# Weight casts issued in steps of the shared expert's groups, and the last stage's early loads in two halves

**Trace summary.** How to read it: one execution, slowest core, us unless ns; L and a number is a source line. 1 busy time by engine, 2 the same in 40 slices (tenths; PEclk the granted TensorE clock), 3 DMA queues, 4 the chain that set the end, 5 groups by cost and what they waited for, 6 DMA issues and landing times.

```text
span 1566.1 us, 19044 instructions; the slowest of 8 cores (1546.3 to 1566.1 us)
## 1 busy us (share of the span) xinstructions
PE 1186.1 (76%) x6405; PEld 552.3 (35%) x6405; DVE 643.6 (41%) x1252; ACT 520.3 (33%) x568; POOL 247.7 (16%) x270
## 2 busy tenths in 40 slices
PE   0677888697644998339988999999999999995000
PEld 0232333232211443114434555555555555552000
DVE  4147588687866726101111222222222222220688
ACT  1147879679843531001211111121111111120112
POOL 3000000000000010000002333333333333310430
PEclk9799899898865999769999999999999999998555
DMA  9999999999894779996389415263653185139894
GB/s 250 146 108 114 107 113 110 123 117 123 165 148 106 159 159 169 120 122 96 88 208 259 165 46 213 109 220 97 249 220 129 54 343 198 45 143 355 289 318 162
DMA packets 60365, 253.13 MB, mean 162 GB/s; under 512 B 24910, under 2 KB 25294, under 8 KB 52816
## 3 DMA queue, kind: packets, MB, share of 16 engines
q0 software_dynamic: 37712, 168.07, 58.3%
q1 hardware_dynamic: 20256, 79.66, 14.0%
q10 hardware_dynamic: 2304, 4.20, 0.7%
HBM read 536.99 MB, written 110.36 MB: 413 GB/s over the span
## 4 chain that ended last, share of the span: by engine, by line
PE 59%; DVE 11%; DMA 10%; ACT 8%; issue 5%; DVEq 4%; another core or an unknown queue 3%; POOL 0%; ACTq 0%; POOLq 0%; SPq 0%
PE po L740 11%; PE pg L710 11%; PE pu L716 11%; ACT arg L815 4%; PE pg L659 4%; PE psc L510 4%; PE pu L666 4%; DMA wbuf<-wb,idxw 3%; PE po L678 3%; DMA ysh_d<-yo 3%; PE pq L483 3%; PE pq L494 2%; DMA wrtb<-wrt 2%; DVE arg L976 2%
## 5 line engine op out<-in xcount | busy, mean ns | idle before, releaser
L815 ACT ACTIVATE arg<-arg 128x2048 bf16<-128x2048 bf16 x128 | 237.7, 1902 | 47.7 <-DVE arg L976 47.4
L873 ACT ACTIVATE sg<-pg 128x512 bf16<-128x512 f32 x161 | 92.1, 573 | 397.6 <-PE pg L710 292.1
L710 PE MATMUL pg<-wbuf,xT 128*128 128x512 bf16 (+1 forms) x936 | 206.2, 363 | 8.0 <-DMA wbuf<-wb,idxw 6.9
L392 POOL DMA_INDIRECT wbuf<-wb,idxw x148 | 146.3, 989 | 407.9 <-PE pu L716 238.1
L510 PE MATMUL psc<-arg,vspb 128*16 128x512 bf16 x512 | 148.2, 420 | 76.2 <-ACT arg L815 75.9
L716 PE MATMUL pu<-wbuf,xT 128*128 128x512 bf16 (+1 forms) x936 | 205.0, 362 | 0.0
L740 PE MATMUL po<-wbuf,hT 128*128 128x512 bf16 x858 | 194.2, 383 | 11.6 <-DMA wbuf<-wb,idxw 11.6
L1392 DVE TENSOR_TENSOR hb<-sg,pu 128x512 bf16<-128x512 bf16 (+1 forms) x117 | 75.3, 644 | 297.9 <-PE pu L716 297.9
L880 ACT ACTIVATE yo<-po 128x512 f32<-128x512 f32 x110 | 65.4, 598 | 344.9 <-PE po L740 219.0
L976 DVE TENSOR_TENSOR arg<-pjw,qw 128x2048 bf16<-128x2048 bf16 x128 | 154.5, 1223 | 48.4 <-PE psc L510 44.7
L716 PEld LDWEIGHTS pu<-wbuf,xT 128*128 128x128 bf16 x936 | 91.8, 98 | 94.5 <-issue 1.3
(11 more groups left out here) (185 smaller groups left out, 1039.8 us busy)
## 6 DMA issues: line engine op xcount, KB each, us to landing
wb<-wp POOLq DMA_DIRECT2D x12, 2048.0 KB, 163.6
eo_d<-yo SPq DMA_DIRECT2D x39, 512.0 KB, 3.1
wb<-wp POOLq DMA_DIRECT2D x6, 2816.0 KB, 188.4
wbuf<-wp POOLq DMA_DIRECT2D x6, 2048.0 KB, 19.7
wb<-wp POOLq DMA_DIRECT2D x6, 1536.0 KB, 162.4
wbuf<-wp POOLq DMA_DIRECT2D x3, 2816.0 KB, 38.4
x<-x SPq DMA_DIRECT2D x4, 2048.0 KB, 22.8
x_d<-x SPq DMA_DIRECT2D x16, 512.0 KB, 33.9
```

The source lines that it names most:

```text
L392: e.indirect_dma_start(out=wbuf[b][:, PBASE[q]:PBASE[q] + PIECE[q]], out_offset=None, in_=d_wb[q][0:n * 128, :], in_offset=bass.IndirectOf ...
L710: r = e.matmul(pg[n % 2][:, 0:w], xT[j % 2][:, k * 128:(k + 1) * 128], wbuf[buf_of(j)][:, o:o + w], start=(k == 0), stop=(k == HC - 1))
L815: e.activation(arg[n % NARG][:], arg[n % NARG][:], AF.Tanh).then_inc(S["s_tanh"], 1)
```

**Old kernel.**

| | before |
|---|---|
| median of 3 runs | 1574.07 us (1566.5 to 1577.12) |
| the profiled execution's own time | 1567.77 us |
| span of the profiled core (slowest of 8: 1546.3 to 1566.1) | 1566.1 us |
| PE / DVE / ACT / POOL busy | 76% / 41% / 33% / 16% |
| HBM read, written over the span | 536.99 MB, 110.36 MB |

**Computes.**

```python
x = x + _layernorm(attn(_layernorm(x)))       # 16-wide local additive attention
x = x + _layernorm(_moe_forward(_layernorm(x)))

# _moe_forward: H = 1024, E = 8 experts, K = 2, I = 1408
scores = jax.nn.softmax(xf @ w_router.T, axis=-1)
topk_w, topk_idx = jax.lax.top_k(scores, K)
topk_w = topk_w / (topk_w.sum(axis=-1, keepdims=True) + 1e-20)
cw = (jax.nn.one_hot(topk_idx, E, dtype=xf.dtype) * topk_w[..., None]).sum(axis=1)
g = jnp.einsum('th,ehi->tei', xf, wg)
u = jnp.einsum('th,ehi->tei', xf, wu)
eo = jnp.einsum('tei,eih->teh', jax.nn.silu(g) * u, wd)
y = jnp.einsum('te,teh->th', cw, eo)
y = y + jax.nn.silu(xf @ wg_s) * (xf @ wu_s) @ wd_s
```

**Change tried.** Before, all that was left of the casts (the last piece of row 4 and the four of row 5, 5 of 24) was issued right behind `R_FIRST`, as the shared expert's stage began. Now the router's wait and the first three gathers come first; two pieces are issued once `t_u` shows two groups' gate and up done, two more after three groups, and the last behind the cast of `R_LAST`'s last piece. In the last stage, the eight pairs of early loads (`ysh` and `x2`) were issued after block 36's eviction; now four are issued after block 37's, when the last block's weights have landed, and four after block 38's. The stores of `R_LAST` from `wbuf[1]` are as before.

```diff
@@ sync_program
-                if m == M1 - 3:
+                if m == M1 - 2:
 
                     e.wait_ge(S["t_o"], 2 * (m + 1))
                     e.wait_ge(S["st_y0"], 16 * (M0 // 2))
                     e.wait_ge(S["st_y1"], 16 * (M0 // 2))
-                    for f in range(8):
+                    e.wait_ge(S["lw3_1"], 16 * (NJ - NA))
+                if m >= M1 - 2:
+                    for f in range(4) if m == M1 - 2 else range(4, 8):
                         load_ysh(f)
                         load_x2(f)
@@ gpsimd_program
             for q in range(NP):
                 cast_in(0, R_FIRST, q, f"ld_e{q}")
-            cast(NCAST - 2, 3)
-            for q in range(NP):
-                cast(NCAST - 1, q)
             e.wait_ge(S["t_u"], IC)
             e.wait_ge(S["t_lg"], 1)
...
             for j in range(3):
                 gather(j)
+
+            e.wait_ge(S["t_u"], 2 * IC)
+            cast(NCAST - 2, 3)
+            cast(NCAST - 1, 0)
+            e.wait_ge(S["t_u"], 3 * IC)
+            cast(NCAST - 1, 1)
+            cast(NCAST - 1, 2)
             for q in range(3):
                 e.wait_ge(S["t_u"], N0 - IC + min(4 * q + 4, IC))
                 cast_in(1, R_LAST, q, f"lw{q}_1")
             e.wait_ge(S["t_o"], 2 * M0)
             cast_in(1, R_LAST, 3, "lw3_1")
+            cast(NCAST - 1, 3)
             e.wait_ge(S["v_tab"], 1)
```

**Effect.** Change in run time: +0.96%.

| | before | after |
|---|---|---|
| median | 1568.35 us (10 runs) | 1583.76 us (10 runs) |
| ratio | 1 | 1.0096, 95% interval 1.0078 to 1.0114 |
| span of the slowest core in the profiled execution | 1566.1 us (core 1) | 1579.4 us (core 6) |
| HBM read, written | 536.99, 110.36 MB | 536.99, 110.36 MB |

The kernel became 1.0% slower, about 15 us. The bytes are the same; only their order changed.

What follows compares the result with a forecast made beforehand. Matmuls should pace the shared expert's stage, but `yo` evictions wait for stores behind casts, with DMA engines full at about 120 GB/s. Sum: -65 + 22 + 20 - 11 = -34 us, less 5 for contention: 1545 us, between 1520 and 1573.

Steps and rivals of the forecast that it cites:

- less 5 for contention: Whole kernel: 5 us taken off the 34 us saving for contention not counted in the forecast.
- four terms: Group 1's waits -65 us, group 2's stores +22, block 2's weight load +20, early loads at the end -11.
- I take away 65 us of group 1's store waits: Shared expert, group 1: with only R_FIRST's casts queued before it, 65 of 72 us of `yo` eviction waits go.
- Group 2's stores cost 22 us: Shared expert, group 2: two casts (3.7 MB, 31 us) issued as down begins put its stores behind them, adding 22 us.
- the prediction's first two terms: Shared expert's stage: -65 us from group 1's store waits and +22 us from group 2's stores behind casts.
- The last cast costs 20 us at block 2: Block 2: row 5's last piece (2.9 MB, 24 us) stands ahead of the weight load in its queue, adding 20 us.
- The early loads held back give 11 us, and the later four pairs cost nothing: Last down: its 11.58 us weight wait mostly goes, 11 us less; later pairs, needed only by tiles 4 to 7, free.
- The named way to slower: All moved casts (96 us) exposed before stores and loads: 96 - 65 - 11 = +20 us, 1594 us; slower by over 1%: 0.11.

**Why the prediction was wrong.**

The prediction was 34 us saved (less 5 for contention); the kernel became 15 us slower. The mechanisms that it named were all there. Each of the four terms was sized in the change's favour, and the last had the wrong sign. By waits and by the kernels with one half of the change alone, the terms should have been about -50 for group 1 (forecast -65), +32 for group 2 (forecast +22), +29 for block 2 (forecast +20) and +8 for the early loads (forecast -11).

**The main cause** is that the spread-out casts stand right ahead of transfers that the matmuls wait for, at two places, and this cost more than the spreading gained. Two casts ahead of group 2's first store made the matmuls wait about 32 us there; the last cast of row 5, 2.9 MB, ahead of block 2's weight load on the one GpSimd queue made them wait 34.1 us where they had waited 5.4 (medians of the cores). Together that is about 61 us, against some 50 us of waits taken out of group 1. With the pacing alone, early loads unchanged, the kernel was 11 us slower. With the last cast moved behind the gate and up loads of block 3, the changed kernel was as fast as the one before (1571.33 us, ratio 1.0008), and likewise with the two others moved behind group 2's down (ratio 0.9978). The rest of the loss is the early loads in halves, 8 us slower by themselves; taken out of the changed kernel, they gave back 4 us.

**"I take away 65 us of group 1's store waits."** The stall went as forecast, but it was shorter. Of the two store pieces in the chain of waits, 39.00 us is a store's time from issue to landing, and 33.49 us is the rest of a store that took 68.7 us. During each the matmuls still had tiles of down to run, so the length of a chain piece is not the idle time of the engine that sets the pace. That idle time stood in the waits of core 1 (500 to 820 us; total us, times, longest us):

```profile
PE po L678 <- ACT yo L880: 30.1, 2, 27.8
PE pg L659 <- ACT sg L873: 21.8, 1, 21.8
```

The most that could be taken away was therefore about 52 us, not 72, and 2 of these belong to group 3; the slow clock after a wait adds 2 to 3 us each.

**"Group 2's stores cost 22 us."** They were predicted in the right place, and cost about 32. Two casts, 3.7 MB together, were queued just before the first store, which then took 37.16 us on core 6 and stopped the matmuls for 29.3 us. Waits for evictions went from 52.0 to 33.8 us (medians), so the experts started only 22 us earlier, where the prediction's first two terms made 43. With these casts issued after group 2's down instead, the waits were 12.3 us, nearly all in group 3, and the time fell by 18 us.

**"The last cast costs 20 us at block 2."** The direction and the mechanism were right; it cost 29 us (5.4 to 34.1). The estimate divided 2.9 MB by the casts' 120 GB/s and got 24 us. But the stores of the last expert's weights ran through the same DMA engines at the same time, and the cast landed 55.5 us after its issue. When it was issued later, behind block 3's gate and up loads, block 2's wait was 6.2 us in the median core and over before the cast was issued. The cast's place in the queue thus made up nearly all of the 29 us. Blocks 3 and 4 then waited some 10 us that they had not waited before, and the median core's whole wait at the start of the experts was 17.9 us.

**"The early loads held back give 11 us, and the later four pairs cost nothing."** This single term was off by the most, 19 us. The 11.58 us were read from one core, the slowest. Five of the eight cores waited only 4 to 5 us there, which is what they gained. The three with the longer wait kept 7.6 to 10.6 us of it; with the halves alone the load of the last block's weights took 10.8 to 14.8 us on these cores with no early load beside it. And the pairs did cost: they ran beside the last block's store and the first gathers, which every core needs before its first mix, and that way grew from 12.9 to 25.4 us. That the pairs themselves are needed only by later tiles was true and beside the point; what they delay is what shares the DMA engines with them (on core 6, from 1440 to 1460 us, the DMA share was 1.01 with both halves of the loads there and 0.76 with the second half issued later). With tiles 4 to 7 loaded only after the first mix, the way was 18.2 us, so they make up about half of the stretch. The other half was not taken apart; the first four pairs, also issued later than before, are the likely reason, but no run shows it.

**The sum.** By the medians of the cores the parts are -22.1 us to the start of the experts, +23.0 in their stage, +12.5 from the last down to the first mix and +0.7 in the mixes: +14 us, with 15 measured. The named way to slower (all moved casts exposed, +20 us) came close to the measured total, but not by its own sum: part of the moved casts was hidden as forecast, so that they added about 61 us of waits and not 96, and the saving was about 50 us in group 1 and none at the end, where that sum assumed 76. The forecast of 1545 us also counted from 1574 us, the median of 3 executions; 10 gave 1568 us.

That pacing can pay is shown by one more kernel: with the middle casts after group 2's down, the last one behind block 3's gate and up loads and the early loads unchanged, the kernel was 20 us faster than before (ratio 0.9871, 0.9830 to 0.9912).

**What to carry to other kernels.**

Price a wait by the idle time of the engine that sets the pace, over all cores, and not by the length of a DMA piece in the chain of waits; the difference was 20 us of 72 here. When bulk transfers are spread out, ask of each new place what small transfer stands behind it in the same queue or beside it on the same engines: a burst sent just ahead of a store that is waited for moves the stall but does not remove it. A transfer that nobody needs yet still costs time if it is issued beside the last store and first gather of a stage's hand-over.

**What the runs showed of the hardware.**

A 512 KB store on the SyncE queue landed in 2.6 us (median of the three of group 1 issued before 640 us, changed kernel, core 6), and in 28 to 69 us while casts from DRAM to DRAM were queued on GpSimd's queue (39.0, 68.7, 60.7 and 28.1 us in the kernel before, core 1; 37.2 and 36.6 us in group 2 of the changed kernel, core 6). The store was slowed far beyond its own size, but not strictly put last: in the kernel before, the first slow one landed at 668 us, while the DMA engines stayed full to about 730 us. The Trainium skill, "DMA: Bandwidth & Descriptors", section "Queues, rings and completion order", says that a DMA engine takes turns between the queues it has work for. The store's landing inside the backlog agrees with that; how large a turn is, no run here shows.

After the wait of 35.3 us at block 2 the granted clock stood at 0.50, the lower level of 1.2 GHz, and the next eight matmuls took 3.57 us instead of the 1.73 us of the same group at full clock. The wait thus cost 2 to 3 us more than its length, and so did that of group 2, behind which 22 matmuls took 7.51 us instead of 4.92.
